# Linear attention with a routed expert stage: two expert tiles inside the last attention chunk, routing one chunk sooner

### Which function is being tuned?

```python
q, k = elu(x @ Wq.T) + 1, elu(x @ Wk.T) + 1; v = x @ Wv.T
kv = einsum('blhd,blhe->blhde', k, v)
out = einsum('blhd,blhde->blhe', q, cumsum(kv, 1)) / clip(einsum('blhd,blhd->blh', q, cumsum(k, 1)), 1e-6)
x = layernorm(x + out.reshape(b, l, 128) @ Wo.T)
# experts: rms norm, logits, softmax, top 2 of 8, weights renormalised
act = gelu(einsum('bld,ehd->bleh', x, gating_w[:, 0])) * einsum('bld,ehd->bleh', x, gating_w[:, 1])
ffn = einsum('bleh,ehd,ble->bld', act, linear_w, combine)
return layernorm(x + ffn)
```

### What was edited?

Tiles 0 and 1 pass the first transposition, the gate matmul and gelu in the last two steps of the attention loop, and tile 2 its transposition; the matmuls that only kept PE busy there (6, 4 and 3 calls) are partly gone. Choosing, placing and the first table of groups 0 to 2 move one or two chunks earlier on DVE. On POOL the `kv` of chunk 15 comes after all rows of group 1, and the rows of group 3 come after the places of tiles 0 and 1. In the tile loop, DVE's routing work of group 3 and the rest of table 1 stand between `activate` and `take`, and ACT's `normalise` two iterations later.

```diff
+EARLY = 2
+        def zinT_ps(k):
+            return B[0 if k < EARLY else 2 + k % 2][:, 0:P]
...
             def fetch_phase(p):
-                ahead = range(QUOTA[p], min(QUOTA[p] + 8, QUOTA[p + 1], BUFS if p < PHASES - 1 else TILES))
+                ahead = range(QUOTA[p], QUOTA[p] + (8 if p == 0 else 0))
...
             def step(g, m, route):                     # POOL
-                if exists(g, m + 2):
+                n = GROUP * g + m + 2
+                if n < CHUNKS - 1:
                     outer(g, m + 2)
-                if route == 0:
-                    roots(g - 1)
-                if route == 0:
-                    if g >= 2:
-                        scatter(g - 2, (2,))
-                if route == 1 and g >= 2:
-                    scatter(g - 2, (3,))
-                if route == 2:
-                    scatter(g - 1, (0,))
-                if route == 3:
-                    scatter(g - 1, (1,))
+                if n == CHUNKS - 1:
+                    scatter(1, (1,))
+                if m == GROUP + 1 and not is_last(g):
+                    roots(g)
+                if g == 1 and 3 <= m < 5:
+                    scatter(0, (m - 3,))
+                if g == 2 and m < 4:
+                    scatter(0, (m,))
+                if g == 2 and m == 4:
+                    scatter(1, (0,))
+                if g == 2 and m == 5:
+                    scatter(1, (2, 3))
+                    outer(g, m + 2)
...
-            scatter(last - 1, (2,))
+            scatter(last - 1)
             roots(last)
             pool.wait_ge(dlog_done, GROUPS)
             pool.tensor_tensor(R1["elog"][:, :], const("euler"), R1["dlog"][:, :], ALU.pow).then_inc(elog_done, 1)
-            scatter(last - 1, (3,))
-            scatter(last)
...
-            for k in range(TILES):
+            for k in range(EARLY):
+                place(k)
+            scatter(last)
+            for k in range(EARLY, TILES):
                 place(k)
...
+            def output(k, b):                          # PE
+                e = expert_of(k)
+                if k == 1:
+                    ranks(last)
+                pe.wait_ge(actT_done, k + 1)
...
+                if is_last(g) and m == GROUP:
+                    pe.wait_ge(rank_used, last)
+                    pe.wait_ge(act_in, 3 * CHUNKS)
+                    turn_in(0, 0)
+                if is_last(g) and m == GROUP + 1:
+                    gates(0, 0)
+                    gates(1, 1)
+                    turn_in(2, 2)
                 if exists(g, m - 2):
                     turn_o(g, m - 2)
...
+                if is_last(g) and m == GROUP:
+                    turn_in(1, 1)
...
-                if is_last(g) and m < GROUP + 1:
-                    keep_warm(6 if m == GROUP else 4, B[1])
+                if is_last(g) and m < GROUP:
+                    keep_warm(4, B[1])
...
-            tiles(pe, (0, turn_in), (1, gates), (3, output), (2, turn_act), beside=beside)
+            tiles(pe, (0, EARLY + 1, turn_in), (1, EARLY, gates), (3, 0, output), (2, 0, turn_act))
...
             def step(g, m, route):                     # DVE
                 def between(i):
-                    if route is not None:
-                        parts[route](g - 1, i)
-                    if route == 3 and g == GROUPS // 2 and i >= 3:
+                    if m == GROUP + 1:
+                        choose(g, i)
+                    if route == 0:
+                        if i == 0:
+                            scale_gap(g - 1)
+                        weigh_and_place(g - 1, i)
+                    if route == 1 and g == GROUPS // 2 and i >= 3:
                         table(0, i - 3)
...
                     if is_last(g):
-                        for i in range(6):
-                            table(1, i)
-                        choose(GROUPS - 1, 3)
-                        choose(GROUPS - 1, 4)
-                        choose(GROUPS - 1, 5)
+                        activate(0, 0)
+                        activate(1, 1)
+                        table(1, 0)
+                        table(1, 1)
+                        for i in range(3, 6):
+                            choose(last, i)
...
-            def beside(k):
-                if k == 0:
-                    choose(last, 6)
-                    choose(last, 7)
-                    choose(last, 8)
-                if k == 1:
-                    normalise_behind()
-                    weigh_and_place(last, 3)
+            def beside(k, b):
+                if k == 3:
+                    for i in range(6, 9):
+                        choose(last, i)
+                    scale_gap(last)
+                if k == 4:
+                    for i in range(3, 9):
+                        weigh_and_place(last, i)
+                if k == 5:
+                    for i in range(2, 6):
+                        table(1, i)
                     ve.wait_ge(rank_used, GROUPS)
                     ve.tensor_copy(cnt_i[:, :], base2[:, :]).then_inc(cnt_done, 1)
-                if k == 2:
-                    for i in range(4, 9):
-                        weigh_and_place(last, i)
-                if 4 <= k < 10 and k % 2 == 0:
-                    table(2, k - 4)
-                    table(2, k - 3)
+                if k == 6:
+                    normalise_behind()
+                if 7 <= k < 13 and k % 2 == 1:
+                    table(2, k - 7)
+                    table(2, k - 6)
...
-            tiles(ve, (3, take), (1, activate), beside=beside)
+            tiles(ve, (1, EARLY, activate), (0, 0, beside), (3, 0, take))
```

More of the change, by code:

```diff
@@ L197, in build @@
         sum_ps = {g: B[i][:, 0:PAIR * D] for i, g in zip(SUM_BANKS, PE_PAIRS)}
-        gate_ps, zinT_ps, actT_ps = B[0:2], B[2:4], B[4:6]
+        gate_ps, actT_ps = B[0:2], B[4:6]
         w_loaded = sem("w_loaded")
@@ L325, in logits_of, with tiles @@
             return y[:, c:c + GROUP, D:D + E]
+        def zinT_ps(k):
+            return B[0 if k < EARLY else 2 + k % 2][:, 0:P]
         def yout_ps(k):
             return B[6 + (k % 2 if k >= QUOTA[-2] else 0)][:, 0:D]
[L331 to L335, removed]
+        def tiles(eng, *stages):
+            for k in range(TILES + max(lag for lag, _, _ in stages)):
+                for lag, first, stage in stages:
+                    if first <= k - lag < TILES:
                         stage(k - lag, (k - lag) % BUFS)
-                beside(k)
         block = ctx.enter_context(nc.Block())
@@ L453, in scatter @@
                 pool.wait_ge(route_done, g + 1)
[L454 to L458, removed]
                 for j in part:
+                    if is_last(g) and j >= GROUP // 2:
+                        pool.wait_ge(v_z_done, j - GROUP // 2 + 1)
+                    else:
+                        pool.wait_ge(z_done, GROUP * g + j + 1)
                     for r in range(K):
@@ L483, in _ @@
                 for m in range(2, 6):
-                    step(g, m, m - 2 if g else None)
+                    step(g, m, None)
             last = GROUPS - 1
-            scatter(last - 1, (2,))
+            scatter(last - 1)
             roots(last)
@@ L592, in ranks @@
                 else:
-                    pe.wait_ge(act_in, 3 * min(CHUNKS, GROUP * (g + 1) + GROUP + 3))
+                    pe.wait_ge(act_in, 3 * min(CHUNKS, GROUP * (g + 1) + GROUP + 2))
                 to = rank_ps[g]
@@ L610, in keep_warm, with look_up, expert_of, turn_in @@
                     pe.matmul(to[:, 0:H * HE], zero[:, 0:P], zero[:, :], start=True, stop=True)
+            last = GROUPS - 1
+            expert = [pe.alloc_register(f"expert{b}") for b in range(4)]
+            def look_up(k):
+                if k in QUOTA:
+                    pe.wait_ge(table_done, QUOTA.index(k) + 1)
+                pe.reg_load(expert[k % 4], tile_e[0:1, at(k)])
+            def expert_of(k):
+                return pe.snap(expert[k % 4], min_val=0, max_val=E - 1)
+            def turn_in(k, b):
+                pe.wait_ge(zin_loaded[b], 16 * (k // BUFS + 1))
+                if k < EARLY:
+                    after(pe, zinT_done, k)
+                elif k == EARLY:
+                    pe.wait_ge(pre_used, 3 * CHUNKS)
+                pe.transpose(zinT_ps(k), zin[:, b, 0:D], const("ident")).then_inc(zinTp_done, 1)
+            def gates(k, b):
+                e = expert_of(k)
+                w = w_g[:, bass.ds(e, 1), :].rearrange("p e h -> p (e h)")
+                pe.wait_ge(zinT_done, max(k + 1, EARLY))
+                if k < EARLY:
+                    pe.wait_ge(qT_done, CHUNKS)
+                after(pe, act_done, k - 1)
+                pe.matmul(gate_ps[b % 2][:, :], zinT[:, b % 2, :], w, start=True, stop=True).then_inc(gate_done, 1)
+                if k + 1 < TILES:
+                    look_up(k + 1)
+            def output(k, b):
+                e = expert_of(k)
+                if k == 1:
+                    ranks(last)
```

(141 more changed lines are left out.)

### Where does the old version spend its time?

How to read it: one execution, slowest core, us unless ns; L and a number is a source line. 1 busy time by engine, 2 the same in 40 slices (tenths; PEclk the granted TensorE clock), 3 DMA queues, 4 the chain that set the end, 5 groups by cost and what they waited for, 6 DMA issues and landing times.

```text
span 183.5 us, 3375 instructions
## 1 busy us (share of the span) xinstructions
PE 158.4 (86%) x799; PEld 110.0 (60%) x799; DVE 124.4 (68%) x445; ACT 81.1 (44%) x294; POOL 121.7 (66%) x109
## 2 busy tenths in 40 slices
PE   7998999978997989479668999999999999889920
PEld 5765765644554656446544776677766777569610
DVE  0279999999999999999987674444344443402960
ACT  2444444445443532127226555565555655400560
POOL 7696555554889998880776777777778756640850
PEclk9999999999999699999999999999999999999996
DMA  4798000000010000011610544554433211117751
GB/s 121 189 416 352 0 5 2 0 0 0 15 33 16 29 29 31 31 44 42 152 44 29 119 123 134 167 132 117 116 98 105 76 40 36 43 43 256 233 162 38
DMA packets 16658, 16.59 MB, mean 90 GB/s; under 512 B 2704, under 2 KB 14480, under 8 KB 16512
## 3 DMA queue, kind: packets, MB, share of 16 engines
q1 hardware_dynamic: 13248, 10.64, 19.8%
q0 software_dynamic: 2304, 4.69, 7.6%
q10 hardware_dynamic: 1088, 1.05, 1.7%
HBM read 9.64 MB, written 6.73 MB: 89 GB/s over the span
## 4 chain that ended last, share of the span: by engine, by line
PE 41%; DVE 32%; issue 11%; DMA 5%; POOL 4%; ACT 2%; DVEq 1%; POOLq 0%; ACTq 0%; SPq 0%
PE bank L684 18%; DVE prod L937 11%; PE bank L696 10%; DVE num L944 7%; PE bank L704 5%; POOL zbuf L461 3%; DMA pl<-both 3%; PE bank L676 2%; DVE bank L955 2%; DVE qk L909 2%; PE bank L526 2%; DVE state_m L922 2%; DVE rden L961 2%; PE bank L610 2%; PE bank L732 1%
## 5 line engine op out<-in xcount | busy, mean ns | idle before, releaser
L497 POOL DMA_INDIRECT both<-yout,zin x39 | 37.3, 957 | 15.3 <-DVE yout L1177 8.9
L442 POOL TENSOR_TENSOR kv<-v,qk 128x1152 f32<-128x1152 f32 x16 | 34.9, 2180 | 16.3 <-DVE qk L909 16.2
L684 PE MATMUL bank<-w_g,zinT 128*128 x78 | 40.0, 595 | 0.6 <-ACT zinT L850 0.6
L461 POOL DMA_INDIRECT zbuf<-rows,slot x32 | 31.5, 983 | 13.6 <-issue 7.8
L696 PEld LDWEIGHTS bank<-w_l,actT 128*128 128x128 f32 x156 | 23.1, 190 | 19.7 <-issue 17.0
L541 PE MATMUL bank<-kv,C 128*128 128x432 f32 (+1 forms) x96 | 34.9, 501 | 0.0
L1177 DVE COPY yout<-bank 128x128 f32<-128x128 f32 x39 | 11.3, 291 | 33.1 <-PE bank L696 33.0
L541 PEld LDWEIGHTS bank<-kv,C 128*128 128x128 f32 x96 | 17.7, 198 | 13.4 <-issue 13.2
L696 PE MATMUL bank<-w_l,actT 128*128 x156 | 24.0, 276 | 1.1 <-ACT actT L860 1.1
L937 DVE TENSOR_TENSOR prod<-bank,qk 128x432 f32<-128x432 f32 (+1 forms) x48 | 23.7, 548 | 0.0
L855 ACT ACTIVATE gelu<-bank 128x256 f32<-128x256 f32 x39 | 15.0, 385 | 16.8 <-PE bank L684 16.8
(11 more groups left out here) (123 smaller groups left out, 259.6 us busy)
## 6 DMA issues: line engine op xcount, KB each, us to landing
zin<-zbuf SPq DMA_DIRECT2D x39, 65.0 KB, 2.0
w_g<-in_gate_w SPq DMA_DIRECT2D x4, 512.0 KB, 8.0
w_l<-in_lin_w SPq DMA_DIRECT2D x1, 1024.0 KB, 10.6
pl<-both SPq DMA_DIRECT2D x4, 256.0 KB, 4.9
pl<-both ACTq DMA_DIRECT2D x4, 256.0 KB, 5.5
out<-pl SPq DMA_DIRECT2D x8, 128.0 KB, 1.8
both<-yout,zin POOLq DMA_INDIRECT x39, 2.3
zbuf<-pads SPq DMA_DIRECT2D x8, 65.0 KB
```

The costliest lines, as they stand in the source:

```text
L442: pool.tensor_tensor(kv[:, s, :].rearrange("p (h e d) -> p h e d", e=HE, d=HD), a, b, ALU.mult).then_inc(kv_done, 1)
L461: pool.indirect_dma_start(zbuf, bass.IndirectOffsetOnAxis(ap=slot[:, g, r, j:j + 1].bitcast(U32), axis=0), rows[:, GROUP * g + j, r, :], N ...
L497: pool.indirect_dma_start(both, bass.IndirectOffsetOnAxis(ap=zin[:, b, D + 1:D + 2].bitcast(U32), axis=0), yout[:, b, :], None).then_inc(p ...
L684: pe.matmul(gate_ps[b % 2][:, :], zinT[:, b % 2, :], w, start=True, stop=True).then_inc(gate_done, 1)
```

### What were the times without the change?

| | before |
|---|---|
| time, median of 3 runs | 186.98 us (186.84 to 187.38) |
| the profiled execution: its time / its span | 185.34 us / 183.5 us |
| busy PE / DVE / POOL / ACT | 86% / 68% / 66% / 44% |
| from 10 to 90 us: busy DVE / PE | 77.61 / 69.59 of 80.00 us |
| from 96 to 100 us: busy PE | 3.42 of 4.00 us |
| from 135 to 145 us: busy PE / DVE | 10.00 / 4.28 of 10.00 us |
| granted TensorE clock from 10 to 90 / from 90 to 155 us | 0.98 / 1.00 |

### What was predicted before the run?

DVE was taken to bound the kernel until chunk 15's output, PE's tile beat to follow. Of 5.8 us gained, 5 were given back, leaving 0.8, put at 1.3 for overlap: 185.7 us, between 182.9 and 187.6.

### What happened to the run time?

Change in run time: +3.0%.

The changed kernel takes 191.50 us, the median of 5 runs (191.16 to 193.83), against 186.98 us before (median of 5). The ratio on record is 1.0303, with a 95% interval of 1.0259 to 1.0346; the two medians alone give 1.024, and the runs of one kernel spread over 1.5 to 2.7 us here. So the change costs 2 to 3%. The profiled execution took 192.38 us with a span of 190.5 us, against 185.34 and 183.5 us, so the two traces lie 7.0 us apart where the medians lie 4.5 us apart.

The account below looks back on a forecast made before the run.

Parts of the forecast that it names:

- better overlap: In the tile loop, some DVE routing pieces may overlap better than counted, so the 0.8 us gain left was put at 1.3.
- the change reorders its work there without removing any, so I leave the attention's end where it is.: Until chunk 15's output, DVE bounds the kernel and its work is only reordered, so the attention's end does not move.
- The early tiles give 5.8 us: Behind the attention, PE's beat of 1.63 us per tile can begin at about 92.4 instead of 98.28, giving 5.8 us.
- DVE's routing in front of `take` gives back 5.0 us: In the tile loop, choice, placing and table work between `activate` and `take` delays the output matmul, costing 5 us.
- The choice with the ranks: In DVE's tile loop, the rest of the choice (1.53 us) with the ranks waiting for it costs about 1.7 us.
- placing: In DVE's tile loop, placing takes about 1.6 us and costs 0.8 us.
- the rest of table 1: In DVE's tile loop, the rest of table 1 takes 1.8 us and costs 1.0 us.
- the three pieces of table 2: In DVE's tile loop, pieces of 0.84, 0.92 and 1.27 us together cost 1.5, as `take` follows `activate` and its gelu.
- The way to the other side that was named: At chunk 15, late rows or `kv` from POOL make the early transposition hold it 2 us: 187.9 us; slower had 0.20.

### Why was the prediction wrong?

The forecast was 185.7 us, faster by 1.3: 5.8 us gained by the early tiles, 5.0 given back in the tile loop, and 0.5 added for better overlap. Measured were 191.5 us, slower by 4.5.

1. **The step that failed: "the change reorders its work there without removing any, so I leave the attention's end where it is."** The attention ended at 96.2 us in the trace, not at 90.7. The change moved the product of gap and root (`r_dlog`) from the end of one chunk to the start of the next, where POOL forms `kv` for a later chunk, and it moved the `kv` of chunk 15 beside `pe`, a product in DVE's placing of group 2. In these places an operation of DVE that reads two tensors of SBUF lasts until `kv` ends: 0.15 became 1.83 us twice, and 0.21 became 2.94 us once. These waits come to 6.1 us, and the attention ended 5.5 us later; this is the main cause of the outcome. With the product on the same spot, but as four operations that read one tensor and a scalar, they took 0.57 us beside the same `kv`. Two kernels that kept the early tiles, and differed only in whether these two pieces lie clear of `kv`, took 188.0 and 192.6 us on the same chip, and the attention ended at 90.9 and 96.5 us. The trace of the kernel before already held the sign: `qk`, with two inputs in SBUF, took 1.35 us beside `kv` and 0.41 us in most chunks.

   The Trainium skill says so on the page "SBUF — State Buffer", in "Summary: rules for kernel authors": where an instruction of VectorE has two SBUF inputs while one of GpSimd reads SBUF, the second to issue waits until the first has finished. In "Who interferes with whom" the page of the Trainium skill adds that an instruction of VectorE with at most one SBUF input does not contend in this way, outside certain faster modes. By these rules of the Trainium skill, and with the 2.18 us of one `kv` from the page of the profile, an estimate is that each such meeting costs up to 2.2 us, and that `prod`, with one input in PSUM, costs nothing; the traces agree for `r_dlog` and `prod`, but `pe` waited 2.7 us, though its record begins 0.67 us before that of `kv`. What held it in these 0.67 us no run shows. It was not POOL's indirect transfer alone, which was then running: with `kv` of chunk 15 moved ahead, the same `pe` took 0.21 us at 84.25, inside such a transfer recorded from 83.57 to 84.53.

2. **The early tiles give 5.8 us: right.** From the end of chunk 15's `o` to the gates of tile 2 went 7.76 us before and 1.83 after, which is 5.93 us less.

3. **DVE's routing in front of `take` gives back 5.0 us, and perhaps half a microsecond less: right in kind, too small.** From tile 2 to tile 12 the lag grew by 5.75 us. The choice with the ranks cost 1.3 us (forecast 1.7), placing 0.65 (0.8), the rest of table 1 0.98 (1.0), and the three pieces of table 2 together 2.8 us where 1.5 were set. So table 2 is the term that was mis-sized; `take` stands behind gelu, the product and the piece. With `take` put first in DVE's loop, 3.1 of the 5.75 us came back between tiles 2 and 12; where the rest arises no run shows.

4. **Missing: the way of the rows after table 1.** The change ends table 1 at 106.3 us instead of 93.2. SP's fetches and pads follow it, so that tiles 15 to 18 lost another 1.0 us. With `take` put first, PE's waits for `take` fell from 3.1 to 0.5 us, but table 1 was later still, PE stood 4.5 us for tile 16, and the kernel took 195.6 us. So not even the sum without the collisions is a gain: -5.93 + 5.75 + 1.04 is +0.9 us. The kernel with the two kinds of collision taken out and table 1 before the loop measured +0.6% (0.17 to 1.05).

5. **The way to the other side that was named**, rows or `kv` from POOL arriving late, was not what happened: in the changed kernel's trace PE waited for neither at chunk 15, and POOL held DVE up by running.

What stays open: how the 3.0% of the changed kernel divides between the two kinds of collision. Taking out the one kind (`r_dlog`) or the other (`pe`) alone moved the attention's end by about 1.9 and 1.8 us, and the time, by the ratios, by 0.9 and 0.1 points of these 3.0, neither clear of the noise. Both together moved the end by 4.1 us and the time by 1.7 points, which is clear. With `kv` of chunk 15 in front the first tiles' rows come later, and PE waited 1.0 us for them; whether this is all that was lost no run shows. And the run with the table before the loop does not price the late table, for a lower clock fell into it.

### What carries over to other kernels?

Before moving a small operation on DVE, look at what POOL does at the new place: four columns with two inputs in SBUF can cost as much as POOL's whole instruction. The wait stands in the profile as busy time of the small operation and not as idle time, so the sign to look for is an operation far above its usual duration, as `qk` was before the change. A form with one SBUF tensor and a scalar operand, an input in PSUM, or a place between two POOL instructions avoids it. And work that is taken from a gap in one engine's program must go somewhere: here 5.9 us of earlier tiles were given back by the pieces now in front of `take` and by a table that every later transfer waits for.

### What did the runs show of the hardware?

- A DVE product of 128x4 elements with both inputs in SBUF took 0.15 us alone and 1.83 us beside POOL's `kv`; as one-column operations with a scalar operand, 0.57 us for all four beside it. DVE's `prod` (one input in PSUM) and `num` (one input) kept their 0.5 and 1.35 us.
- POOL's indirect transfers alone did not hold up such operations in the places looked at: in the changed kernel `taken<-mcum`, with two inputs in SBUF, took 0.17 us at 105.58, inside one that is recorded from 105.55 to 106.53, and with `kv` of chunk 15 moved ahead `pe` took 0.21 us at 84.25, inside one from 83.57 to 84.53.
- The 455 KB of spare pads took 5.2 us to land in the changed kernel. In the run with `take` first, the fetch of tile 16 was sent 0.7 us behind them, at 122.2 us, and PE could begin that tile only at 127.0 us; the median landing of a fetch was 2.1 us in that stretch.
- TensorE's granted clock fell to its lower level, 1.2 GHz, in places where PE had stood: to 0.50 from 127 to 133 us in the run with `take` first, after 4.5 us without the rows of tile 16, and to 0.74 and 0.50 from 98 to 102 us in the run with both kinds of collision taken out and table 1 early, after 1.6 us without the choice. In the kernel before, a wait of 1.3 us for the choice, with PE busy 0.74 of 2.00 us from 94 to 96, left it at 1.00. At the lower level the gates of a tile took 1.91 to 2.07 us instead of 1.02, so each of the first two waits cost more than itself.
